# Thirty-three more idle matmuls on zeros in front of four waits of TensorE

### What does this kernel compute?

```python
def _L0_attn_ref(x, w_qkv, w_swiglu, w_out):
    q, k, v = jnp.split(_rms(x) @ w_qkv.T, 3, axis=-1)
    w = jnp.exp(_rms(k))
    y = jax.nn.sigmoid(_rms(q)) * (jnp.cumsum(w * v, axis=1) / (jnp.cumsum(w, axis=1) + 1e-06))
    u, g = jnp.split(y @ w_swiglu.T, 2, axis=-1)
    return x + u * jax.nn.silu(g) @ w_out.T
...
def _L1_attn_ref(...):                        # x: tokens, 256 wide; INNER 512, 8 heads of 64
    conv = silu(causal_conv4(x @ in_proj_w.T) + conv_b)       # X
    dt = jax.nn.softplus(jnp.einsum('blhp,hp->blh', X, dt_w) + dt_b)
    decay = jnp.exp(dt[..., None] * A); drive = dt[..., None] * Bp * X
    s = scan(lambda s: decay * s + drive)
    y = Cp * s + Dp * X
    return (y * jax.nn.sigmoid(x @ gate_proj_w.T)) @ out_proj_w.T
...
x = _layernorm(x + _L0_attn_ref(x, ...))      # x: 2 x 2048 x 256
x = _layernorm(x + _L0_ffn_ref(x, ...))       # base + shared LoRA + 2 of 6 routed LoRAs
x = _layernorm(x + _L1_attn_ref(x, ...))
x = _layernorm(x + _L1_ffn_ref(x, ...))       # 2 of 8 experts and a shared one, SwiGLU
```

### What was edited?

Ten more idle matmuls (20 instead of 10) ahead of the first tile of the first FFN, and new ones in chain B: 8 ahead of the "dt" step of unit 2, 11 ahead of the "dtp" step of unit 3 and 4 ahead of the "dt" step of unit 3. They stand behind the claim of the bank and ahead of the wait for the operand. The order of the steps, the banks and all other work stay as they are.

```diff
@@ -787,7 +787,7 @@
                             if i == 0 and kind == "g":
                                 if f == 0:
-                                    keep_awake(dst, 10)
+                                    keep_awake(dst, 20)
                                 weights("eu" if which else "swi", u == 0)
@@ -876,6 +876,8 @@
                     dst = claim(("B", u, "dtp", 0, 0))
+                    if u == 3:
+                        keep_awake(dst, 11)
                     pe.wait_ge(X_ok[s].sem, X_ok[s].at(c, CT))
@@ -883,6 +885,8 @@
                     for pair in range(0, CT, 2):
                         dsts = [claim(("B", u, "dt", 0, j)) for j in (pair, pair + 1)]
+                        if pair == 0 and u in (2, 3):
+                            keep_awake(dsts[0], 8 if u == 2 else 4)
                         if pair == 0:
                             pe.wait_ge(dt_ok[s].sem, dt_ok[s].at(c, 1))
```

### Where does the old version spend its time?

How to read it: one execution, slowest core, us unless ns; L and a number is a source line. 1 busy time by engine, 2 the same in 40 slices (tenths; PEclk the granted TensorE clock), 3 DMA queues, 4 the chain that set the end, 5 groups by cost and what they waited for, 6 DMA issues and landing times.

```text
span 379.8 us, 7027 instructions; the slowest of 8 cores (377.5 to 379.8 us)
## 1 busy us (share of the span) xinstructions
PE 337.0 (89%) x2475; PEld 233.5 (61%) x2475; DVE 300.7 (79%) x802; ACT 277.9 (73%) x526; POOL 117.5 (31%) x160
## 2 busy tenths in 40 slices
PE   1986979889989999999999979967877999999894
PEld 1574868777576566556785654644746656567772
DVE  2689789896779976867799997987888978986733
ACT  4689879887778889676469667947764989865541
POOL 2003424515212454533312232212343131215223
PEclk9998999999999999999999995989999999999989
DMA  6990097400200034020052005002002010000100
GB/s 168 323 311 8 17 275 242 154 2 2 44 14 2 0 58 138 3 55 2 0 90 50 2 0 58 0 3 55 0 2 56 3 28 2 1 2 2 42 3 16
DMA packets 24427, 21.17 MB, mean 56 GB/s; under 512 B 17816, under 2 KB 22680, under 8 KB 23880
## 3 DMA queue, kind: packets, MB, share of 16 engines
q1 hardware_dynamic: 24392, 20.72, 21.0%
HBM read 15.99 MB, written 0.52 MB: 43 GB/s over the span
## 4 chain that ended last, share of the span: by engine, by line
PE 41%; ACT 21%; DVE 17%; issue 9%; DMA 6%; POOL 4%; SPq 2%; POOLq 0%; ACTq 0%; DVEq 0%
PE bank L683 12%; PE bank L685 10%; PE bank L684 10%; ACT L953 5%; DVE X L1443 4%; POOL hTl L1603 3%; DMA xa<-in_x_dram 3%; ACT hTh L1054 2%; PE bank L751 2%; PE bank L890 2%; ACT Wh L961 2%; DVE sg L1396 2%; SPq L646 2%; DMA X<-in_wpack_dram 2%; ACT sg L1045 2%
## 5 line engine op out<-in xcount | busy, mean ns | idle before, releaser
L1603 POOL TENSOR_TENSOR hTl<-sg,hTh 128x256 f16<-128x256 f32 (+5 forms) x76 | 62.2, 820 | 170.0 <-ACT hTh L1054 169.7
L953 ACT ACT_TABLE_LOAD x50 | 64.2, 1283 | 5.0 <-DVE prob L1260 1.5
L683 PE MATMUL bank<-yTh,Wh 128*128 128x256 f16 (+1 forms) x192 | 60.7, 316 | 5.1 <-POOL yTl L1594 3.6
L685 PE MATMUL bank<-yTh,Wl 128*128 128x256 f16 (+1 forms) x192 | 60.6, 316 | 0.0
L684 PE MATMUL bank<-yTl,Wh 128*128 128x256 f16 (+1 forms) x192 | 60.6, 316 | 0.0
L683 PE MATMUL bank<-Wh,hTh 128*128 128x256 f16 (+1 forms) x184 | 51.2, 278 | 5.5 <-POOL hTl L1603 4.7
L1045 ACT ACTIVATE sg<-bank 128x256 f32<-128x256 f32 (+5 forms) x76 | 32.3, 426 | 26.4 <-PE bank L685 14.9
L685 PE MATMUL bank<-Wh,hTl 128*128 128x256 f16 (+1 forms) x184 | 51.0, 277 | 0.0
L684 PE MATMUL bank<-Wl,hTh 128*128 128x256 f16 (+1 forms) x184 | 50.9, 277 | 0.0
L1396 DVE SCALAR_TENSOR_TENSOR sg<-bank,sg 128x256 f32<-128x256 f32 (+5 forms) x76 | 35.3, 472 | 15.1 <-PE bank L685 7.8
L1443 DVE SCALAR_TENSOR_TENSOR X<-pj,sm,X 128x256 f32<-128x256 f32 (+1 forms) x72 | 43.2, 613 | 2.5 <-ACT X L1113 1.5
(11 more groups left out here) (180 smaller groups left out, 821.7 us busy)
## 6 DMA issues: line engine op xcount, KB each, us to landing
xa<-in_x_dram SPq DMA_DIRECT2D x8, 256.0 KB, 6.3
drive<-in_wpack_dram SPq DMA_DIRECT2D x2, 1024.0 KB, 8.5
mine_y<-in_wpack_dram SPq DMA_DIRECT2D x1, 1024.0 KB, 10.9
pj<-in_wpack_dram SPq DMA_DIRECT2D x1, 1024.0 KB, 10.5
tok<-in_x_dram SPq DMA_DIRECT2D x4, 256.0 KB, 5.8
tok<-in_x_dram SPq DMA_DIRECT2D x2, 512.0 KB, 6.6
X<-in_wpack_dram SPq DMA_DIRECT2D x1, 1014.0 KB, 12.3
pj<-in_wpack_dram SPq DMA_DIRECT2D x1, 896.0 KB, 5.8
```

The lines of the kernel that those rows point to most:

```text
L683: pe.matmul(dst, lhs[0], rhs[0], start=first, stop=False, skip_group_check=True)
L685: return pe.matmul(dst, lhs[1], rhs[0], start=False, stop=last, skip_group_check=True)
L953: act.preload_act_table_set(functions)
L1603: pool.tensor_tensor(hTl[0:m, n % HR, 0:cols], sg_of(which, u, i)[0][0:m], hTh[0:m, n % HR, 0:cols], ALU.subtract).then_inc(h_lo, 1)
```

### How long did it take before?

| | |
|---|---|
| time, median of 3 runs | 383.34 us (382.0 to 383.43) |
| the profiled execution | 381.89 us, span of its slowest core 379.8 us |
| spans of the 8 cores | 377.5 to 379.8 us |
| mean granted TensorE clock of the cores | 0.970 to 0.977 |
| PE busy | 337.0 us (89%) |
| DVE busy | 300.7 us (79%) |
| ACT busy | 277.9 us (73%) |
| POOL busy | 117.5 us (31%) |
| chain that ended last | PE 41%, ACT 21%, DVE 17%, issue 9%, DMA 6%, POOL 4% |

### What was predicted before the run?

TensorE, at half clock after idling, was taken to bound behind unit 2's dt wait. Terms 2.1 + 0.9 + 0.3 + 0.2 = 3.5 us, less some 0.5 absorbed, gave 3.0 us gained: 380.3 us, between 377.3 and 383.3.

### Faster or slower?

The edit saved 0.55% of the run time.

The changed kernel takes 381.12 us (median of 6 executions, 380.04 to 381.44) against 383.34 us (median of 5) for the kernel before: 0.9945 of its time, 95% interval 0.9922 to 0.9967. In a second session on another chip the same comparison gave 0.9942 (0.9919 to 0.9965), so the gain is about 0.55%, or 2.1 to 2.2 us. The interval of the first comparison is a gain of 0.33 to 0.78%, so whether it is above 0.5% is not settled.

The account below looks back on a forecast made before the run.

Parts of the forecast that it names:

- What bounds there: Behind unit 2's dt wait, 233 to 238 us: TensorE, busy throughout at clock 0.50, bounds; VectorE and ScalarE only partly busy.
- Nothing real should be delayed.: At the FFN tile, unit 2's dt and unit 3's dtp: idle matmuls fill 2.3 of 3.60, 1.9 of 2.40, 2.6 of 3.04 us.
- Unit 2's term, 2.1 us: Held clock behind unit 2's dt step: at most 2.1 us, from core 3 ending at 377.7 us against core 2's 379.8.
- 0.5 us of idle time left: Before unit 3's dtp matmuls: eleven idle matmuls fill 2.6 of 3.04 us, about 0.5 stays idle, clock expected at 1.00.
- 0.9 + 0.3 us: At unit 3: 0.9 us back from dtp matmuls at full clock, perhaps 0.3 us from the work behind.
- The first FFN tile, 0.2 us: At the first FFN tile: TensorE gains over 1 us, but VectorE and ScalarE are nearly full, so 0.2 us counts.
- The sum: Whole kernel: 2.1 + 0.9 + 0.3 + 0.2 = 3.5 us, less some 0.5, a gain of 3.0 us.
- the 0.5 us that later waits were to absorb: At later waits: some 0.5 us of the summed 3.5 us gain is lost, leaving 3.0 us.
- The way to the other side: Idle matmuls late on some cores delay dt by 1.9 us, clock falls elsewhere: near 385.5 us; chance of slower 0.08.

### Why was the prediction nearly right, and where it was not?

The prediction was 380.3 us, a gain of 3.0; measured were 381.1 us and a gain of 2.2. The main cause of the gain is that TensorE keeps its full clock behind waits in which it used to stand idle, most of all behind unit 2's dt step, whose four matmuls wait for a softplus that ScalarE and VectorE make. With the eight idle matmuls there alone the kernel took 381.9 us against 383.5 us before it (ratio 0.996, 0.993 to 0.999), and the stretch from there to unit 3's dtp step, which had taken 21.6 to 24.0 us by core, took 21.7 us on all eight.

- **What bounds there.** The prediction read TensorE as the bound behind unit 2's dt step, since it was busy throughout at a clock of 0.50 while VectorE and ScalarE had gaps. That holds: with the clock at 1.00 the same core had this stretch done 2.4 us sooner.
- **"Nothing real should be delayed."** The idle matmuls were to fit into the waits. At three of the four places they do, on every core: 1.91 us of 2.47 at unit 2's dt, 2.57 of 4.67 at unit 3's dtp, and at the first FFN tile 1.4 us of idle time are left. The four at unit 3's dt did not fit everywhere. On cores 0 and 6, whose clock had fallen at the dtp step just before, TensorE came to this wait late, and they held the dt matmuls back by 0.2 to 0.3 us. The kernel was not run without these four alone.
- **Unit 2's term, 2.1 us.** It was read as an upper bound from the spans of two cores of one profile, one that kept its clock and one that didn't. But the core that kept it was said to be slow elsewhere, and that makes 2.1 us a lower bound: a core whose clock had fallen for long gained 2.4 us there (core 0: 23.97 to 21.56 us). The error to the other side is larger: the clock had fallen on five cores of eight, for long only on three, so the mean gain of that stretch is 1.2 us (22.73 to 21.57). In time the eight are worth 1.6 us when added alone and 0.9 us when taken out of the changed kernel. For the time the term was sized too high.
- **The step that failed: "0.5 us of idle time left" at unit 3, and the clock at 1.00 from there.** The prediction subtracted the eleven (2.6 us) from a wait of 3.04 us, read on a core that came to it late because its clock had been at half for some 10 us. On the three cores that had come at full clock, and on one whose fall had been short, the wait was already 4.4 to 4.6 us before. With the fall at unit 2 removed every core comes early: the wait is 4.67 us, 2.10 us of it stay idle, and the clock fell there on cores 0, 1 and 6. Where it held, the stretch from unit 3's dtp step to the next long wait (1.6 us, near 283 us) took 32.48 us, and where it fell 33.6, nearly what it took before. Two of these three cores had the longest spans (378.0 and 377.7 us). With 19 idle matmuls instead of 11 only 0.35 us stayed idle, the clock held on all eight cores, and three executions took 378.9 to 379.8 us. The prediction's value for a held clock (0.9 + 0.3 us) was right, at 33.77 - 32.48 = 1.3 us; that it holds everywhere was not.
- **The first FFN tile, 0.2 us.** Too small. With ten idle matmuls the clock fell right behind this tile on 23 of 24 cores, with twenty on none. The 187 us from the first FFN matmul to unit 2's dtp step took 188.2 us on the mean of 24 cores with ten idle matmuls and 187.0 us on 24 with twenty. Busy shares of 80 to 90% of VectorE and ScalarE were read as "no room", but they don't say which engine the next steps wait for. The one core that kept its clock with ten took 186.9. In the time of the slowest core the ten were worth about 0.5 us (two executions, 382.9 us against 383.5).
- **The sum.** Its nearness to the mean is luck. On the mean of the cores 0.9 us came at the first FFN tile where 0.2 were forecast, 1.2 at unit 2 where 2.1 were forecast, and 0.9 at unit 3 where 1.2 were forecast; the 0.5 us that later waits were to absorb were 0.1 behind the 283 us wait. These and 0.1 us between unit 2's dtp and dt make 3.0 of the 3.2 us by which the mean span fell in the profiled execution; in the rest the cores differ from the start, ahead of the first FFN matmul. Over all executions the parts added alone lowered the mean span by 1.0 us (unit 2), 0.8 (FFN tile) and 0.7 (unit 3, these two from two executions each), and the whole change by 2.5 in the second session: on the mean they add up. But the time is that of the slowest of eight, and each has its own falls. Core 0 gained 2.41 us at unit 2, nothing in the first stretch (187.88 us both times), lost 0.22 us at unit 3 (33.39 to 33.61) and 1.37 us behind the 283 us wait (93.65 to 95.02), where its clock had held before and fell now. So it ended at 378.0 us, after 378.6.
- **The way to the other side.** The prediction feared that idle matmuls come late on some cores, that the clock falls at another wait instead, and that the time ends near 385.5 us (the 1.9 us it names for this give 385.2 from 383.3). Both came in part: the four at unit 3's dt were 0.2 to 0.3 us late on two cores, and the clock fell at the 283 us wait on five cores, four before. But no stretch on the mean grew by more than 0.1 us.

That the same wait drops the clock on one core and not on another is no measuring error. Before the change all eight cores idled 2.39 or 2.40 us ahead of unit 2's dt step; core 0 then ran at 0.50 and core 3 at 1.00. The Trainium skill ("TensorE: Matmul & The Clock Gate", Part 1, "What's actually happening") says that the window in which the chip looks at TensorE's activity is free-running, so that the moment at which the clock rises in a kernel depends on where in it the first matmul lands. These traces agree with that, and show it for the falls: equal idle times, different outcomes by core and by execution.

### What carries over to other kernels?

Idle matmuls in a wait of TensorE cost nothing as long as they end before the operand comes; where a core came late to the wait, four of them cost it 0.2 to 0.3 us. How much idle time may be left is a matter of chance on each core: with 2.10 us left at unit 3's dtp step the clock fell on 8 of the 16 cores in the two profiled executions of the changed kernel, while with 0.8 to 1.4 us left at the FFN tile and 0.56 at unit 2's dt it fell on none of them, nor on any of eight with 0.35 left at dtp. The time is set by the unluckiest of the eight. Size the filling by the wait as it will be once the clock holds ahead of it (a core of the same profile that held its clock shows it), and leave some tenths of a microsecond. A gain that is read as a mean of the cores arrives at the time in full only when it comes on every core.

### What did the hardware show that was not expected?

In the second session the clock had a level between the two. The windows of cores 7 and 4 in the same execution of the changed kernel:

```profile
148.00:152.00 4.00, 4.00 (x17) 1.63 (x15) 3.55 (x8) 3.94 (x8) 0.00 (x0) 0.81 0.01 2
152.00:156.00 4.00, 4.00 (x23) 2.51 (x22) 3.89 (x15) 1.95 (x5) 2.50 (x3) 0.81 0.03 6
```

```profile
148.00:152.00 4.00, 4.00 (x22) 2.13 (x21) 3.82 (x14) 3.14 (x7) 1.16 (x2) 1.00 0.01 2
152.00:156.00 4.00, 4.00 (x26) 2.35 (x25) 3.96 (x10) 2.02 (x4) 2.51 (x3) 1.00 0.02 6
```

TensorE was busy throughout on both, at 0.81 on core 7 and at 1.00 on core 4 of the same die. Cores 6 and 7 were at 0.81 from about 145 to 160 us, cores 0 to 3 for some 4 to 6 us near 146 us, and cores 4 and 5 not at all. Without unit 2's eight, in the same session, cores 6 and 7 showed it for the same 15 us, cores 2 and 3 for some 6, and cores 0 and 1 not. Cores 6 and 7 needed 1.5 to 2 us more for the first stretch, from the first FFN matmul to unit 2's dtp step (189.0 and 189.5 us against 187.5 on the mean of the other six in the changed kernel, 189.5 on both in the other). The Trainium skill ("TensorE: Matmul & The Clock Gate", Part 1, the note on the peak-current limiter) states such a level, 13/16 of the clock, for a whole die once three of its cores run dense matmuls. The level agrees; that it takes the whole die does not, since cores 4 and 5 kept 1.00 while 6 and 7 did not.
